# A graph kernel whose ranking stage works out the group indices, and whose record pass reads three parts in one matmul

## The edit

The group indices of all 944 chunks of both orders (1888 columns of `idx_all`) are worked out inside the ranking stage: a table is built at the end of the counting stage, and five of each eight ranking chunks do four columns each. The record and the maxima pass lose their comparison, their shift matmuls and their index, and ScalarE copies the index from the table. In the record pass one matmul of 99 columns gives the three parts side by side, and VectorE sums them from PSUM with a reduction; before, ScalarE copied the sum out. The lags of both passes change. The conversion of the edge ids moves into a block of its own.

```diff
+IN_TURNS = (0, 2, 3, 5, 6, 7, 1, 4)[0:-(-CHX // 2 // (CH // DEEP))]
+IQ = CH // DEEP * len(IN_TURNS)
...
-        idx_ab = sbuf(top, "idx_ab", [P, CHX], I32)
-        idx_ba = sbuf(top, "idx_ba", [P, CHX], I32)
+        idx_all = sbuf(top, "idx_all", [P, QUAD * IQ], I32)
+        idx_ab = idx_all[:, 0:CHX]
+        idx_ba = idx_all[:, CHX:2 * CHX]
...
+                        pe.wait_ge(of_ok, 5)
+                        for k, (s, a, z) in enumerate(pieces):
+                            if k:
+                                pe.wait_ge(taken, 2 * k)
+                            pe.matmul(ps_f[0:NB + 1, 0:z - a], base[:, s, :], of_block[:, s, a:z], start=True, stop=True)
+                            pe.matmul(ps_g[0:NB + 1, 0:z - a], steps[:, s, :], of_block[:, s, a:z],
+                                      start=True, stop=True).then_inc(table_ok, 1)
...
+                        dve.memset(cell_from[:], 0.0)
+                        dve.memset(cell_steps[:], 0.0)
...
+                        dve.wait_ge(of_ok, 1)
+                        dve.tensor_scalar(chunk_past[:], chunk_end[:], is_last[:], None, ALU.add).then_inc(of_ok, 1)
+                        for s in range(2):
+                            dve.tensor_scalar(of_block[:, s, :], chunk_id[0:NB, :], chunk_start[:, s:s + 1], None, ALU.is_ge)
+                        dve.wait_ge(of_ok, 2)
+                        for s in range(2):
+                            last = dve.tensor_scalar(past_it[:, s, :], chunk_id[0:NB, :], chunk_past[:, s:s + 1], None,
+                                                     ALU.is_ge)
+                        last.then_inc(of_ok, 1)
+                        dve.wait_ge(of_ok, 3)
+                        for s in range(2):
+                            dve.tensor_tensor(of_block[:, s, :], of_block[:, s, :], past_it[:, s, :],
+                                              ALU.subtract).then_inc(of_ok, 1)
+                        for k, (s, a, z) in enumerate(pieces):
+                            c, n = s * CHX + a, z - a
+                            dve.wait_ge(table_ok, k + 1)
+                            dve.tensor_tensor(cell_from[:, c:c + n], ps_f[0:NB + 1, 0:n], chunk_from[0:NB + 1, a:z],
+                                              ALU.subtract).then_inc(taken, 1)
+                            dve.tensor_copy(shift[:, 0:n], ps_g[0:NB + 1, 0:n]).then_inc(taken, 1)
+                            dve.wait_ge(taken, 2 * k + 2)
+                            dve.tensor_tensor(shift[0:1, 0:n], shift[0:1, 0:n], chunk_from[0:1, a:z],
+                                              ALU.add).then_inc(cut_ok, 1)
+                            split(dve, shift[:, 0:n], lambda i: cell_steps[:, c:c + n, i], cut_ok, 6 * k + 1)
+                            dve.wait_ge(cut_ok, 6 * k + 6)
...
+                def index_of(u, r):
+
+                    return u // DEEP * (QUAD * len(IN_TURNS)) + QUAD * IN_TURNS.index(r)
...
+                            if r in IN_TURNS:
+                                x = index_of(u, r)
+                                for i in range(QUAD):
+                                    last = pe.matmul(ps_u[r % 2][:, XI + 3 * i:XI + 3 * i + 3],
+                                                     ge[:, r % RING, i * P:(i + 1) * P],
+                                                     cell_steps[:, bass.ds(x + i, 1), :].rearrange("k o w -> k (o w)"),
+                                                     start=True, stop=True)
                             last.then_inc(U_ok, 1)
...
+                            if r in IN_TURNS:
+                                dve.tensor_tensor(ge[:, r % RING, :].rearrange("k (i p) -> k i p", i=QUAD),
+                                                  iota_n[0:NB + 1, :].unsqueeze(1).to_broadcast([NB + 1, QUAD, P]),
+                                                  cell_from[:, bass.ds(index_of(u, r), QUAD)].unsqueeze(2)
+                                                  .to_broadcast([NB + 1, QUAD, P]), ALU.is_ge)
...
                         def move_places(c, u, r):
                             dve.wait_ge(U_ok, c + 1)
+                            if r in IN_TURNS:
+                                dve.tensor_reduce(shifts[:, r, :], ps_u[r % 2][:, XI:XI + 3 * QUAD].rearrange(
+                                    "p (i w) -> p i w", w=3), AX, ALU.add)
...
+                            if r in IN_TURNS:
+                                dve.wait_ge(places_ok, c + 3)
+                                dve.scalar_tensor_tensor(out=idx_all[:, bass.ds(index_of(u, r), QUAD)], in0=shifts[:, r, :],
+                                                         scalar=node_id[:, 0:1], in1=last_group[:].to_broadcast([P, QUAD]),
+                                                         op0=ALU.add, op1=ALU.min)
...
-        def group_compare(dve, ge, blk, s, c, r):
-
-            load_blocks(dve, blk, c, r)
-            return dve.tensor_scalar(ge, iota_n[0:NB + 1, :], chunk_from[0:NB + 1, bass.ds(c, 1)],
-                                     first_group[:, s, bass.ds(block_of(dve, r), 1)], ALU.add, ALU.is_ge)
-
-        def group_shift(pe, out, ge, blk, s, c, r):
-            load_blocks(pe, blk, c, r)
-            b = block_of(pe, r)
-            for k in range(3):
-                last = pe.matmul(out, ge, shift_parts[:, s, bass.ds(b, 1), k], start=k == 0, stop=k == 2)
-            return last
-
-        def group_index(dve, out, shift, c):
-            return dve.scalar_tensor_tensor(out=out, in0=shift, scalar=cols(group_id, c, 1), in1=last_group[:],
-                                            op0=ALU.add, op1=ALU.min)
...
                     def fetch(c, u, r):
-                        pool.wait_ge(idx_ok, c + 3)
-                        went_on(pool, pool_went_on)
-                        pool.wait_ge(rel_ok, c + 1)
+                        pool.wait_ge(idx_ok, c + 1)
...
-                    def keep_idx(c, u, r):
-                        act.wait_ge(idx_ok, c + 3)
-                        act.copy(cols(idx_ba, c, 1), idx[:, r, :]).then_inc(idx_kept, 1)
+                    def copy_idx(c, u, r):
+                        act.wait_ge(rel_ok, c + 1)
+                        act.copy(idx[:, r, :], cols(idx_ba, c, 1)).then_inc(idx_ok, 1)
 
                     def keep_rel(c, u, r):
...
-                    def keep_rows(c, u, r):
-                        act.wait_ge(read_ok, c + 3)
-                        act.wait_ge(kept[r], came(u, 1, DEEP))
-                        act.copy(rows[:, r], ps_r[r % 2][:, 0:TPC * SW].rearrange("p (j w) -> p j w", j=TPC)
-                                 ).then_inc(rows_ok, 1)
-
-                    act.sem_inc(rows_ok, 2)
-                    act.sem_inc(idx_kept, DEEP)
                     act.sem_inc(rel_ok, DEEP)
-                    staggered(act, (2, keep_idx), (4, keep_rel), (8, keep_rows), chunks=CHX, ring=DEEP)
+                    staggered(act, (0, copy_idx), (4, keep_rel), chunks=CHX, ring=DEEP)
...
-                    def shift(c, u, r):
-                        pe.wait_ge(ge_ok, c + 1)
-                        pe.wait_ge(idx_ok, c + 1)
-                        group_shift(pe, ps_x[r % 2][:, 0:1], ge[:, r % 2, :], blk_b, 1, c, r).then_inc(shift_ok, 1)
...
                         b = block_of(pe, r, 1)
                         for j in range(TPC):
-                            for k in range(3):
-                                last = pe.matmul(ps_r[r % 2][:, j * SW:(j + 1) * SW], onT[:, r % 2, j * P:(j + 1) * P],
-                                                 S_parts[:, bass.ds(b, 1), k, :].rearrange("p o f -> p (o f)"),
-                                                 start=k == 0, stop=k == 2)
+                            last = pe.matmul(ps_r[r % 2][:, j * 3 * SW:(j + 1) * 3 * SW], onT[:, r % 2, j * P:(j + 1) * P],
+                                             S_parts[:, bass.ds(b, 1), :, :].rearrange("p o k f -> p (o k f)"),
+                                             start=True, stop=True)
                         last.then_inc(read_ok, 1)
 
-                    staggered(pe, (8, read), (5, spread_ids), (0, shift), chunks=CHX, ring=DEEP)
+                    staggered(pe, (2, read), (0, spread_ids), chunks=CHX, ring=DEEP)
...
-                    def compare(c, u, r):
-                        if not isinstance(c, int) or c >= 2:
-                            dve.wait_ge(shift_ok, c - 1)
-                            went_on(dve, dve_went_on)
-                        group_compare(dve, ge[:, r % 2, :], blk_b, 1, c, r).then_inc(ge_ok, 1)
-
-                    def index(c, u, r):
-                        dve.wait_ge(shift_ok, c + 1)
-                        went_on(dve, dve_went_on)
-                        dve.wait_ge(idx_kept, c + 1)
-                        went_on(dve, dve_went_on)
-                        dve.wait_ge(rel_ok, c + 1)
-                        group_index(dve, idx[:, r, :], ps_x[r % 2][:, 0:1], c).then_inc(idx_ok, 1)
 
```

(156 more changed lines are left out.)

## The computation

```python
x = layernorm(x + attention(x, src, dst))            # softmax over the edges of a dst, s_src = x @ w
x = layernorm(x + flow_mlps(x, src, dst, attr_16))   # both directions, summed by node, then an MLP
x = layernorm(x + spline_conv(x, src, dst, attr_2))
x = layernorm(x + relu(concat(x, mean of x[src] by dst) @ W + b))
```

## The kernel as it stood

| | |
|---|---|
| time, median of 3 (lowest, highest) | 22592.48 us (22586.84, 22594.14) |
| the profiled execution: its time, its span | 22611.42 us, 22609.0 us |
| busy share of the span: PE, PEld, DVE, ACT, POOL | 83%, 71%, 68%, 27%, 47% |
| counting stage | 0 to 625 us |
| ranking stage | 625 to 4600 us; each scatter on POOL takes 974 ns on average (3136 of them), and successive ones start about 1.27 us apart |
| record pass | 4680 to 6640 us |
| maxima pass | 6660 to 8540 us |
| the four layers | the rest |

### One profiled run, no edit

The page is one execution under the profiler, slowest core; times in us unless marked ns, Lnnn a source line. Parts: engine busy times, 40 slices in busy tenths (PEclk is TensorE's granted clock), DMA queues, the critical chain, the costliest instruction groups (busy, mean ns, idle before and its releaser), DMA issues. The chain is left out here.

```text
span 22609.0 us, 673722 instructions
## 1 busy us (share of the span) xinstructions
PE 18726.0 (83%) x174034; PEld 16031.5 (71%) x174035; DVE 15296.9 (68%) x37510; ACT 6135.0 (27%) x21497; POOL 10585.4 (47%) x12591
## 2 busy tenths in 40 slices
PE   9888888878877778988889999778999997778533
PEld 9777777756667776776777777666999996555322
DVE  7666666655568888875555555665888876656665
ACT  0111111112224542223443333112333331124211
POOL 0677777744444446650013333772222237700475
PEclk9555555555559999999999999998999999955555
DMA  2011111122234454453457777333233321222223
GB/s 118 23 26 26 26 26 26 26 51 64 64 79 132 132 131 120 124 104 149 183 196 229 230 230 210 99 100 55 84 84 84 84 74 49 49 53 83 75 70 57
DMA packets 2158240, 2163.03 MB, mean 96 GB/s; under 512 B 365594, under 2 KB 1863514, under 8 KB 2150490
## 3 DMA queue, kind: packets, MB, share of 16 engines
q1 hardware_dynamic: 1634906, 1330.94, 19.2%
q0 software_dynamic: 387328, 769.26, 14.6%
q10 hardware_dynamic: 135936, 61.93, 1.0%
HBM read 1330.55 MB, written 830.18 MB: 96 GB/s over the span
## 5 line engine op out<-in xcount | busy, mean ns | idle before, releaser
L442 POOL DMA_INDIRECT edges_a<-rec_s,slot x3136 | 3053.3, 974 | 1574.9 <-issue 1543.0
L1402 POOL DMA_INDIRECT rows<-flow_src,idx x944 | 906.8, 961 | 3063.6 <-ACT idx L1412 3036.1
L494 PE MATMUL ps_l<-places,onT_s 98*128 98x98 f32 x6272 | 1929.5, 452 | 0.0
L1238 POOL DMA_INDIRECT rows_xd<-x_src,idx_xd x944 | 999.3, 1059 | 1629.6 <-ACT idx_xd L1248 1424.4
L494 PEld LDWEIGHTS ps_l<-places,onT_s 98*128 98x128 f32 x6272 | 1720.4, 335 | 33.3 <-issue 0.2
L1733 PE MATMUL ps_v<-w_lo,U_lo 128*128 128x160 f32 x7552 | 1721.4, 310 | 0.0
L1735 PE MATMUL ps_v<-w_hi,U_hi 128*128 128x160 f32 x7552 | 1642.6, 299 | 0.0
L812 PE MATMUL ps_s_sa<-ident,rows_sa 128*128 128x128 f32 x7552 | 1137.8, 296 | 378.2 <-DVE s_max L863 303.0
L640 POOL DMA_INDIRECT rec_sb<-edges_a,idx_sb x944 | 892.5, 945 | 1107.4 <-ACT src_rel L654 738.8
L769 POOL DMA_INDIRECT rows_sa<-s_src_rows,idx_sa x944 | 892.4, 945 | 1011.4 <-DVE idx_sa L602 584.3
L541 DVE TENSOR_TENSOR picked<-ps_l,on_src_s 128x392 f32<-128x392 f32 x784 | 444.4, 567 | 1342.2 <-PE ps_l L496 1342.2
(11 more groups left out here) (279 smaller groups left out, 49908.1 us busy)
## 6 DMA issues: line engine op xcount, KB each, us to landing
flow_src<-rows_fs SPq DMA_DIRECT2D x944, 256.0 KB
onT<-dst_one_hots SPq DMA_DIRECT2D x1888, 128.0 KB
flow_back<-H SPq DMA_DIRECT2D x944, 130.0 KB
dst_one_hots<-onT_sa SPq DMA_DIRECT2D x944, 128.0 KB
onT_e<-dst_one_hots SPq DMA_DIRECT2D x944, 128.0 KB
rec<-edges_a SPq DMA_DIRECT2D x1888, 64.0 KB
x_src<-rows_xs SPq DMA_DIRECT2D x944, 96.0 KB
s_src_rows<-rows_sb SPq DMA_DIRECT2D x944, 66.0 KB
```

The lines of the kernel that those rows point to most:

```text
L442: pool.indirect_dma_start(rows_a, bass.IndirectOffsetOnAxis(ap=slot[:, r, j:j + 1], axis=0), rec[:, r, j, :], None).then_inc(scattered[r], 16)
L494: pe.matmul(ps_l[r % 2][:, j * NB:(j + 1) * NB], onT[:, r % RING, j * P:(j + 1) * P], before, start=True, stop=False)
L1238: pool.indirect_dma_start(rows[:, r].rearrange("p j w -> p (j w)"), None, source, bass.IndirectOffsetOnAxis(ap=idx[:, r, :], axis=0)).then ...
L1402: pool.indirect_dma_start(rows[:, r, :], None, flow_src, bass.IndirectOffsetOnAxis(ap=idx[:, r, :], axis=0)).then_inc(rows_in[r], 16)
```

## On the chip

Change in run time: +1.7%.

The changed kernel takes 22972.0 us (median of 4, 22958.98 to 22988.2) against 22591.22 us before (median of 4 here, 22586.84 to 22594.14): a ratio of 1.0169, 95% interval 1.0153 to 1.0185. The profiled execution took 22958.98 us.

What follows compares the result with a forecast made beforehand. GpSimd paces ranking, a serial TensorE-VectorE loop bounds the record pass, and VectorE is 89% busy in the maxima pass before the change. Terms 10 + 35 + 385 - 410 give 20 us slower; forecast 22605 us, range 22400 to 22780.

Steps and rivals of the forecast that it cites:

- The added work of the ranking stage hides: Ranking stage: added comparison, matmuls, reduction and index each under 0.8 us of a 5.07 us chunk, hidden behind GpSimd; 10 us.
- The record pass becomes a serial loop of 2.50 us a chunk: Record pass: spread, comparison, sum, read and handoffs run one after another, 2.50 us against 2.09 a chunk; 385 us slower.
- The handoffs: Record pass: the part of the 2.50 us serial loop allowed for handoffs, 0.17 us a chunk.
- The clock stays at 0.50 in the record pass: Record pass: TensorE idle half the time, so granted clock stays 0.50; full clock would save some 400 us of the sum.
- The maxima pass saves 410 us: Maxima pass: VectorE loses comparison, index and one register load in four chunks; period from 2.01 to 1.57 us, 410 us less.
- The tables cost 35 us: Table build ahead of ranking: four pieces of about ten VectorE instructions each and two memsets, serial; 35 us.
- The strongest way to a slow time: Record pass: strided sum of three parts costs 0.75 us instead of 0.57, adding 170 us in the serial loop; 22780 us.

Runs made afterwards that it cites:

- three other changed kernels with right indices: The changed kernel with the sum one step earlier (21741.54 us), with the three parts added in PSUM again (21957.98 us), or with the comparison at another place (22762.16 us).

## Afterwards

### Why the prediction was wrong

The main cause of the loss is the order in the record pass: VectorE sums the three parts three steps after the comparison, so TensorE's read of a chunk waits for the last operation of VectorE's turn, and VectorE's next turn waits for the matmuls behind that read. The pass took 2512 us against 2003 before; with the sum put one step earlier and nothing else changed, 1289 us, and the kernel took 21741.54 us instead of 22972.0, some 850 us less than before the change. The second cause is a run of VectorE operations, one right after the other, that holds up GpSimd's scatters in the ranking stage, 228 us; with the added comparison moved away from the two next to it, 17 us of that were left.

The forecast was 22605 us. Its terms, +10, +35, +385 and -410 us, add up to +20, which on 22592 us gives 22612; it was put 7 us lower. Of the 367 us by which the measured time is higher, the ranking stage accounts for 218 and the record pass for 124. Point by point:

- *The added work of the ranking stage hides, because GpSimd paces it and TensorE and VectorE have slack: +10 us.* This step failed. GpSimd does pace it, and the slack was there: without the comparison the added matmuls, reduction and index cost nothing (4023 us against 4026). But VectorE's work is not free for GpSimd. Most scatters take 0.96 us. One that starts while VectorE runs operations with two SBUF inputs ends 0.83 us after the end of such an operation instead: in the two one-hot comparisons that were there before, after the one in which it started; with the added comparison ahead of them, after the third. The comparison made a run of some 1.2 us out of one of 0.63 us in five chunks of eight; the mean scatter went from 974 to 1045 ns, 223 us over 3136 scatters. The sign was in the trace before: the mean of 974 ns stood above the 0.96 us of most scatters, and one of 1.01 us started in a one-hot comparison.

```profile
2500.51 0.36 DVE L511 TENSOR_TENSOR on_src_s<-iota,blk 128x392 bf16<-128x392 bf16 x1
2500.69 1.01 POOL L442 DMA_INDIRECT edges_a<-rec_s,slot  x1 [0.30 <-issue]
2502.00 0.96 POOL L442 DMA_INDIRECT edges_a<-rec_s,slot  x1 [0.30 <-issue]
```

- *The record pass becomes a serial loop of 2.50 us a chunk: +385 us.* The mechanism was right and the term too small: 2.63 us on average, +509 us. The work was sized well (comparison to sum 0.67 us against 0.70, sum 0.56 against 0.57, read and spread together 0.99 to 1.02 against 1.06). The handoffs were not: 0.17 us were allowed for both, a figure that no row gives, and they take 0.16 us from the spread's last matmul to the comparison and 0.25 us from the end of the sum to the next weight load. 944 times the excess of 0.24 us is 227 us, of which the smaller work gives back some 100.
- *The clock stays at 0.50 in the record pass; at the full clock it would save some 400 us.* It stayed there in the profiled execution, before and after. The level is 1.2 GHz; TensorE was busy 38% of the pass. That the full clock would have saved so much no run shows.
- *The maxima pass saves 410 us, because VectorE loses work there.* Right in size: 390 us, 1.61 us a chunk against the 1.57 forecast, with VectorE still busy for 1364 of 1560 us. No run tests the reason by itself.
- *The tables cost 35 us.* Right: 36 us.
- *The strongest way to a slow time was a sum at 0.75 us.* It was not that: the reduction of 396 elements from PSUM took 559 ns.

Not in the sum: the stages after the maxima pass, which the change leaves alone, took 35 us less (14010.0 against 14045.5). In the three other changed kernels with right indices the same stages took 14019, 14034 and 14028 us, so 24 of the 35 us lie within what the changed kernels differ by among themselves; the rest stays open.

The Trainium skill, in "SBUF — State Buffer", section "Who interferes with whom", says that a VectorE instruction with two SBUF inputs contends with a GpSimd instruction that reads SBUF, and in its section "Summary: rules for kernel authors" that the second to issue is blocked until the first finishes. The traces agree: a scatter takes its list of slots from SBUF, and those that were held up ended 0.83 to 0.85 us after the end of such an instruction, though in a run of three after the third. The section on interference also infers that a `tensor_tensor` does not hold up the making of a DMA's descriptors; here a scatter of 0.96 us took 1.71 us beside three of them, so the measurement decides: the start of an indirect DMA can be held up. Had that rule been priced, the step on the ranking stage would have had a term of its own.

### What to carry to other kernels

Where two engines hand buffers to each other, follow the wait of each through one turn of both: whether the stage that frees a buffer stands in the same step as its use or in the one before decides between about the sum of their times and little more than the longer of them, here 2.63 us or 1.33 us a chunk with the same work. When GpSimd paces a stage by indirect DMAs, an operation added to an idle VectorE need not be free (here one of 0.68 us, in five chunks of eight, cost 228 us): see whether it reads two operands from SBUF, and do not put it next to others that do. A forecast near zero that is the sum of two large terms, +385 and -410, deserves a range that lets each of them miss.

### What the runs showed of the hardware that was not expected

- A scatter that starts in a run of three VectorE operations with two SBUF inputs waits for the whole run, and between 1500 and 2500 us took up to 2.01 us instead of 0.96; one that starts in the first of two waits for that one alone. One that was under way before a run began isn't slowed: of the 132 such scatters in the same stretch none took more than 0.97 us.
- A handoff from VectorE to TensorE and one back took 0.25 and 0.16 us in the record pass of the changed kernel, when the waiting engine stood ready.
- In two of the four executions of the changed kernel the mean granted clock was 0.93 instead of 0.78, and they took 22982.08 and 22988.2 us, no less than the other two (22958.98 and 22961.92). Which stages ran at the higher level isn't known. An estimate: in the profiled execution the clock is at 0.50 in one stretch from 633 to 7438 us, the ranking stage and the record pass; 6806 of 22957 us at full instead of half the clock would raise the mean by 0.148, from 0.78 to the 0.93 seen. If it was that stretch, the full clock made the two stages together no shorter. It stays open.
